# A new order of work within each batch step of a mixture, attention and routed feed-forward kernel

**Profile.** How to read it: one execution, slowest core, us unless ns; L and a number is a source line. 1 busy time by engine, 2 the same in 40 slices (tenths; PEclk the granted TensorE clock), 3 DMA queues, 4 the chain that set the end, 5 groups by cost and what they waited for, 6 DMA issues and landing times.

```text
span 288.2 us, 4672 instructions
## 1 busy us (share of the span) xinstructions
PE 212.7 (74%) x1343; PEld 176.9 (61%) x1344; DVE 214.1 (74%) x373; ACT 115.6 (40%) x239; POOL 189.6 (66%) x108
## 2 busy tenths in 40 slices
PE   7699997997899899899889563050500489999960
PEld 3587786885787787778769422030300489899960
DVE  4797797797997979979979989859484226566640
ACT  5543446445545465375362320110010055556630
POOL 1044470799997997988979859903772006677772
PEclk9999999999999999999999965555555559999995
DMA  6984225003233033033000095000237321333300
GB/s 201 346 300 148 80 76 146 1 6 117 98 111 109 0 109 111 1 109 113 1 2 0 17 406 234 0 0 28 106 113 208 92 62 46 98 89 94 86 24 0
DMA packets 14245, 28.04 MB, mean 97 GB/s; under 512 B 2303, under 2 KB 8193, under 8 KB 14224
## 3 DMA queue, kind: packets, MB, share of 16 engines
q1 hardware_dynamic: 12000, 23.87, 25.7%
q0 software_dynamic: 1504, 3.23, 3.4%
q10 hardware_dynamic: 720, 0.68, 0.9%
HBM read 23.32 MB, written 4.91 MB: 98 GB/s over the span
## 4 chain that ended last, share of the span: by engine, by line
POOL 39%; issue 26%; DVE 13%; PE 9%; DMA 7%; SPq 2%; ACT 2%; ACTq 1%; POOLq 1%; DVEq 0%
POOL pv_prod L376 21%; POOL gu_lo L356 7%; POOL out L407 6%; POOL pv_prod L415 3%; POOL qk_prod L366 2%; DMA pv_prod<-slot_dram 2%; DVE mixed L967 2%; PE gu_bank L732 2%; DMA gu<-in_experts 1%; DMA slot_dram<-empty 1%; DVE score L946 1%; DVE hid L822 1%; PE x L663 1%; PE x L743 1%; DMA cb<-in_cond 1%
## 5 line engine op out<-in xcount | busy, mean ns | idle before, releaser
L575 PE MATMUL gu_bank<-xt_hi,gu_hi 128*128 128x256 f32 x192 | 60.8, 317 | 7.2 <-DVE hid L822 4.3
L366 POOL TENSOR_TENSOR qk_prod<-qkv 128x2048 f32<-128x2048 f32 x8 | 36.5, 4566 | 28.1 <-ACT qkv L481 28.1
L576 PE MATMUL gu_bank<-xt_lo,gu_hi 128*128 128x256 f32 x192 | 53.5, 279 | 0.0
L577 PE MATMUL gu_bank<-xt_hi,gu_lo 128*128 128x256 f32 x192 | 53.4, 278 | 0.0
L590 PE MATMUL y_bank<-hid,down 128*128 128x256 f32 x192 | 49.0, 379 | 0.0
L448 ACT ACTIVATE gelu<-gu_bank 128x512 f32<-128x512 f32 x48 | 28.7, 597 | 46.1 <-PE gu_bank L577 46.0
L822 DVE SCALAR_TENSOR_TENSOR hid<-gu_bank,weight,gelu 128x512 f32<-128x512 f32 x48 | 35.6, 744 | 15.2 <-ACT gelu L448 15.1
L575 PEld LDWEIGHTS gu_bank<-xt_hi,gu_hi 128*128 128x128 f32 x192 | 36.3, 189 | 11.7 <-issue 6.6
L967 DVE TENSOR_REDUCE mixed<-pv_prod 128x128 f32<-128x2048 f32 x16 | 36.3, 2277 | 0.9 <-POOL pv_prod L376 0.8
L356 POOL TENSOR_TENSOR gu_lo<-gu,gu_hi 128x1024 fp32r<-128x1024 f32 x14 | 33.4, 2385 | 5.4 <-ACT gu_hi L442 5.4
L590 PEld LDWEIGHTS y_bank<-hid,down 128*128 128x128 f32 x192 | 33.8, 189 | 4.7
(11 more groups left out here) (156 smaller groups left out, 355.5 us busy)
## 6 DMA issues: line engine op xcount, KB each, us to landing
gu<-in_experts SPq DMA_DIRECT2D x14, 512.0 KB, 3.6
fw<-in_ffn SPq DMA_DIRECT2D x8, 578.0 KB, 7.1
down<-in_experts SPq DMA_DIRECT2D x17, 256.0 KB, 3.7
pv_prod<-slot_dram SPq DMA_DIRECT2D x23, 133.0 KB, 2.1
gu<-in_experts SPq DMA_DIRECT2D x6, 256.0 KB, 4.3
c<-in_consts SPq DMA_DIRECT2D x1, 903.5 KB, 7.2
xt<-in_x_t SPq DMA_DIRECT2D x1, 896.0 KB, 7.1
slot_dram<-empty SPq DMA_DIRECT2D x5, 133.0 KB, 3.6
```

What stands on the lines that cost most here:

```text
L366: nc.gpsimd.tensor_tensor(qk_prod[:, 1], q.unsqueeze(2).broadcast_to([128, NH, NH, DH]), k.unsqueeze(1).broadcast_to([128, NH, NH, DH]), A ...
L575: pe.matmul(o, gu_hi[i][:, a:a + 128], xt_hi[:, cols], start=True, stop=False)
L576: pe.matmul(o, gu_hi[i][:, a:a + 128], xt_lo[:, cols], start=False, stop=False)
L577: last = pe.matmul(o, gu_lo[i][:, a:a + 128], xt_hi[:, cols], start=False, stop=True)
```

**Starting point.**

| what | value |
|---|---|
| median of 3 runs | 290.05 us (289.91 to 294.55) |
| profiled execution: its time, its span | 290.06 us, 288.2 us |
| busy over the span: TensorE, VectorE, GpSimd, ScalarE | 74%, 74%, 66%, 40% |
| GpSimd: one product of 128x2048, one low part of 128x1024 | 4.55 us, 2.39 us |
| VectorE: one sum of 128x2048, one hidden unit | 2.28 us, 0.74 us |
| GpSimd's products of q and k for batches 4 and 6 start at | 110.55 us and 150.79 us |
| last hidden unit of batch 7 starts at | 161.89 us |
| the 16 scatters on GpSimd | 198.63 us to 218.74 us |
| first tile's rows of the last part arrive | 227.80 us |

**Task.**

```python
# per batch b: top-2 of softmax(cond_8[b]) weights experts e, a shared expert has weight 1
y = sum(w[e] * (gelu(x @ gate[e]) * (x @ up[e])) @ down[e])
# attention among the 16 heads (h, g) of one token, Dh = 8
q = y @ Wq + bq
k, v = split((y @ Wdown + bdown) @ Wup + bup)
att = softmax(einsum('bthd,btgd->bthg', q, k) / sqrt(Dh))
x1 = x + einsum('bthg,btgd->bthd', att, v) @ Wout + bout
# LoRA by cond_8, then top-1 routing of each token
t = x1 @ W_base.T + b_base + 2 * lora(x1, cond_8)
logits = t @ switch_w + switch_b
r = argmax(softmax(logits))
out = x1 + max(softmax(logits)) * (gelu(t @ w1[r] + b1[r]) @ w2[r] + b2[r])
```

**Modification.** The steps of all engines get another order: ScalarE takes y first and the exponential after the second unit; q/k/v is made as two separate halves (tile 1, then tile 0), and their copies are taken in the opposite order; GpSimd does one low part and the values of tile 1 of batch n-2 ahead of the product of q and k; VectorE sums the scores of tile 1 one step later, and x1 and token rows come one step later (`has(n, 4)`). In the first batches the experts are chosen from the logits, ahead of the softmax; the constants are loaded in two parts behind the first experts; the splitting of the rest of x goes from VectorE to ScalarE and GpSimd; the bias pieces are spread between the units. Routing has two groups in place of three, and the slots of the first come behind the last sums. `WARM_UP` goes from 16 to 12.

```diff
-ROUTES = ((0, TT - 4), (TT - 4, TT - 2), (TT - 2, TT))
+ROUTES = ((0, TT - 4), (TT - 4, TT))
...
-WARM_UP = 16
+WARM_UP = 12
...
-FIELDS = [("cond_rows", B), ("wdown_t", D), ("up", 3 * D), ("bdown", 3), ("wout", D), ("bout", 1),
-          ("wbase", D), ("base", D), ("bbase", 3), ("lora_a", D), ("lora_b", D), ("lora_bt", D),
-          ("ident", D), ("switch_w", E), ("switch_b", E), ("one", 3), ("pick", 3),
+FIELDS = [("wdown_t", D), ("up", 3 * D), ("bdown", 3), ("bbase", 3), ("lora_bt", D), ("ident", D), ("switch_w", E),
+          ("switch_b", E), ("one", 3), ("pick", 3),
+          ("cond_rows", B), ("wout", D), ("bout", 1), ("wbase", D), ("base", D), ("lora_a", D), ("lora_b", D),
           ("earlier_row", D), ("falling", E), ("region", E), ("ramp", E * TT), ("up_to", E * E), ("slot_tile", OWNED)]
 AT, CONST_W = {}, 0
 for _name, _width in FIELDS:
     AT[_name] = (CONST_W, _width)
     CONST_W += _width
+FOLD_W = AT["cond_rows"][0]
...
-            def gate_up_halves(k, src):
+            def gate_up_half(k, src, half):
                 cols = src.rearrange("p (m w) -> p m w", m=2)
-                sp.dma_start(half_of(gu[k], 0), cols[:, :, 0:256]).then_inc(gu_half_in[k], 16)
-                sp.dma_start(half_of(gu[k], 1), cols[:, :, 256:512]).then_inc(gu_in[k], 16)
-
-            gate_up_halves(2, experts[E, :, 0:2 * F])
+                sp.dma_start(half_of(gu[k], half), cols[:, :, half * 256:half * 256 + 256])\
+                    .then_inc((gu_half_in, gu_in)[half][k], 16)
+
+            gate_up_half(2, experts[E, :, 0:2 * F], 1)
             sp.dma_start(down[4][:], experts[E, :, 2 * F:3 * F]).then_inc(down_in[4], 16)
-            sp.dma_start(c[:], consts).then_inc(const_in, 16)
-            sp.dma_start(wqkv[:, 0:D], wq).then_inc(wq_in, 16)
 
             sp.wait_ge(chosen_done, 1)
 
@@ -293,7 +296,8 @@
                 e = sp.value_load(chosen[0:1, b, k:k + 1], min_val=0, max_val=E - 1)
                 src = experts[bass.ds(e, 1)].rearrange("a p f -> p (a f)")
                 if b == 0:
-                    gate_up_halves(k, src[:, 0:2 * F])
+                    gate_up_half(k, src[:, 0:2 * F], 0)
+                    gate_up_half(k, src[:, 0:2 * F], 1)
                 else:
                     sp.wait_ge(gu_lo_done[k], split_to(b - 1))
                     sp.dma_start(gu[k][:], src[:, 0:2 * F]).then_inc(gu_in[k], 16)
@@ -304,11 +308,14 @@
 
             expert_load(0, 0)
             expert_load(0, 1)
+            sp.dma_start(c[:, 0:FOLD_W], consts[:, 0:FOLD_W]).then_inc(fold_in, 16)
             sp.dma_start(xt[:, S:], x_t[:, S:]).then_inc(x_in[1], 16)
-            sp.dma_start(ids[:], token_ids).then_inc(ids_in, 16)
             sp.wait_ge(chosen_done, 2)
             expert_load(1, 0)
+            sp.dma_start(wqkv[:, 0:D], wq).then_inc(wq_in, 16)
+            sp.dma_start(c[:, FOLD_W:], consts[:, FOLD_W:]).then_inc(const_in, 16)
             expert_load(1, 1)
+            sp.dma_start(ids[:], token_ids).then_inc(ids_in, 16)
             sp.wait_ge(ones_set, 3)
...
-            low_halves(0, 1)
+            def low_rest(i):
+                a, end = X_PARTS[i]
+                pool.wait_ge(rest_hi_done, i)
+                nc.gpsimd.tensor_tensor(xt_lo[:, a:end], xt[:, a:end], xt_hi[:, a:end].bitcast(F32), ALU.subtract)\
+                    .then_inc(rest_lo_done, 1)
...
-                wait(pool, s["pv_done"], 2 * b - 1 + tile)
+                wait(pool, s["pv_done"], 2 * b - tile)
...
             def step(n):
+                if n == 0:
+                    low_halves(0, 1)
+                    low_rest(1)
+                elif n < B:
+                    low(n, 1)
+                if has(n, 2) and n - 2 < B - 1:
+                    values(n - 2, 1)
                 if has(n, 1):
                     prod1(n - 1)
+                if n == 1:
+                    low_rest(2)
+                if n + 1 < B:
+                    low(n + 1, 0)
                 if has(n, 2):
                     values(n - 2, 0)
-                if n + 1 < B:
-                    low(n + 1, 0)
-                if has(n, 2) and n - 2 < B - 1:
-                    values(n - 2, 1)
-                if n + 1 < B:
-                    low(n + 1, 1)
 
...
+            act.dma_start(half_of(gu[2], 0), experts[E, :, 0:2 * F].rearrange("p (m w) -> p m w", m=2)[:, :, 0:256])\
+                .then_inc(gu_half_in[2], 16)
             act.dma_start(xt[:, 0:S], x_t[:, 0:S]).then_inc(x_in[0], 16)
-            act.wait_ge(rt, 2)
-            nc.scalar.activation(r_exp[:], r_exp[:], ACT.Exp).then_inc(r_expd, 1)
...
+            def high_rest(i):
+                a, end = X_PARTS[i]
+                act.wait_ge(x_in[1], 16)
+                nc.scalar.activation(xt_hi[:, a:end], xt[:, a:end], ACT.Copy).then_inc(rest_hi_done, 1)
+
             high_halves(0, 2)
+            act.wait_ge(rt, 2)
+            nc.scalar.activation(r_exp[:], r_exp[:], ACT.Exp).then_inc(r_expd, 1)
 
             def step(n):
                 if has(n, 0):
                     unit(n, 0)
                 if n == 0:
                     high_halves(0, 0)
-                if has(n, 2):
-                    exponential(n - 2)
+                if has(n, 1):
+                    take_y(n - 1)
+                if has(n, 4):
+                    take_rows(n - 4)
+                if has(n, 0) and n > 0:
+                    high(n, 1)
                 if has(n, 0):
                     unit(n, 1)
                 if n == 0:
                     high_halves(0, 1)
+                if has(n, 2):
+                    exponential(n - 2)
+                if n == B + 1:
+                    route_exp(0)
+                if has(n, 0):
+                    unit(n, 2)
                 if has(n, 1):
-                    take_y(n - 1)
-                if has(n, 0):
-                    unit(n, 2)
+                    take_kv0(n - 1)
+                    take_q1(n - 1)
+                if has(n, 0):
+                    unit(n, 3)
+                if has(n, 3):
+                    take_mixed(n - 3)
+                if n == 0:
+                    high_rest(1)
+                if has(n, 0):
+                    unit(n, 4)
                 if n == 0:
                     fold_out()
-                if has(n, 1):
-                    take_qkv(n - 1)
-                if has(n, 0):
-                    unit(n, 3)
+                if has(n, 0):
+                    unit(n, 5)
+                if n == 1:
+                    high_rest(2)
                 if n + 1 < B:
                     high(n + 1, 0)
-                if has(n, 3):
-                    take_mixed(n - 3)
-                if n >= B + 1:
-                    route_exp(n - B - 1)
-                if has(n, 0):
-                    unit(n, 4)
-                if n + 1 < B:
-                    high(n + 1, 1)
-                if has(n, 0):
-                    unit(n, 5)
-                if has(n, 3):
-                    take_rows(n - 3)
 
             pipeline(step)
 
-            route_exp(2)
+            route_exp(1)
...
-            def qkv(b):
+            def qkv1_mm(b):
 
                 if b == 0:
                     pe.wait_ge(wq_in, 16)
@@ -634,12 +669,15 @@
                     pe.wait_ge(eff_done, 3)
                 pe.wait_ge(s["y_read"], b + 1)
                 wait(pe, s["row_read"], b - 2)
+                pe.matmul(x1[:, 0:3 * D], ones_b[0:3, :], bias_rows[:, 0:3 * D], start=True, stop=False)
+                pe.matmul(x1[:, 0:3 * D], y[:, 128:256], wqkv[:], start=False, stop=True).then_inc(s["qkv_mm"], 1)
+
+            def qkv0_mm(b):
+
                 wait(pe, s["prod_done0"], b)
                 wait(pe, s["sub_done"], b)
-                for j, to in ((1, x1), (0, x0)):
-                    pe.matmul(to[:, 0:3 * D], ones_b[0:3, :], bias_rows[:, 0:3 * D], start=True, stop=False)
-                    pe.matmul(to[:, 0:3 * D], y[:, j * 128:(j + 1) * 128], wqkv[:], start=False, stop=True)\
-                        .then_inc(s["qkv_mm"], 1)
+                pe.matmul(x0[:, 0:3 * D], ones_b[0:3, :], bias_rows[:, 0:3 * D], start=True, stop=False)
+                pe.matmul(x0[:, 0:3 * D], y[:, 0:128], wqkv[:], start=False, stop=True).then_inc(s["qkv_mm"], 1)
 
...
             def step(n):
                 if has(n, 0):
-                    if n < 4:
-                        pe.wait_ge(x_lo_done, (1, 2, 2, 3)[n])
+                    if n == 0:
+                        pe.wait_ge(x_lo_done, 1)
+                    if n == 1:
+                        pe.wait_ge(rest_lo_done, 1)
+                    if n == 3:
+                        pe.wait_ge(rest_lo_done, 2)
                     gate_up(n, 0)
                 if has(n, 1):
                     down_proj(n - 1, NU - 2)
+                    down_proj(n - 1, NU - 1)
+                if has(n, 4):
+                    token_rows(n - 4)
                 if has(n, 0):
                     gate_up(n, 1)
                 if has(n, 1):
```

(235 more changed lines are left out.)

10 lines of the change are left out of this document (5 added, 5 removed).

**Outcome.** The kernel now needs 2.5% less time.

The changed kernel took 283.1 us (median of 4 runs, 282.56 to 284.38) against 290 us before: 0.975 times the time before, with a 95% interval of 0.971 to 0.980. Of the four runs of the kernel before, two took 289.91 and 290.05 us and two, in a slower state, 294.55 and 295.9 us; the ratio is that of the fast ones. The profiled execution took 284.38 us, the longest of its four, with a span of 282.5 us.

A forecast was written before the change was run, and what follows sets the result against it. Up to the gathered feed-forward part no single engine was taken as the bound: GpSimd, TensorE and VectorE work about 18 us of a 20 us step and wait for each other. 290 - 5.5 - 5 - 1 = 278.5 us, range 272 to 286.5 us.

The forecast's parts named there:

- the steps: Steps per batch: GpSimd's wait for q/k/v and TensorE's for x1 go, about 19 us a step, 5.5 us less in all.
- the first batch: First batch's hidden units: about 2 us each, so the sixth starts near 21 us, not 26.12 us; 5 us less.
- the end: Last sums and routing: clearing comes several us earlier, but the sixteen scatters then set the end; 1 us less.
- The forecast's way to a loss: Values wait for later score sums, period at least 20 us; later weights cancel first-batch gain, scatters 4 us late: 293 us.

**Why the time fell by 7 us and not by 11.5 us.**

The kernel went from 290 us to 283.1 us (0.975 times). The main cause is the shorter step per batch, from 20.12 to 18.01 us. The two profiled executions differ by 5.7 us, less than the medians, as that of the changed kernel was the longest of its four. In them the five steps from batch 2 to batch 7 took 88.8 us instead of 98.6 us, 9.8 us less. The start gave 5.1 us of that back, mainly by one VectorE instruction that stood still beside a GpSimd instruction. The forecast was 278.5 us, from three terms: 5.5 us for the steps, 5 us for the first batch, 1 us for the end. Two of them missed in opposite directions, the steps by 4.3 us too little and the start by 10.1 us too much, so that the total came out within 5 us is in part luck.

**The steps: right in direction, mis-sized.** The forecast said that the waits of GpSimd for q/k/v (1.8 us) and of TensorE for x1 (1.25 us) go, and allowed 1.1 us a step, 5.5 us in all, since three engines above 90% "will not interlock without loss". They did interlock, almost without loss: with all orders changed GpSimd and TensorE were busy 20.00 of 20 us and VectorE 19.89 us. The step is bounded by work, 18 us on each of three engines. That bound was in the profile before, and the loss that was allowed for had no row behind it. The forecast's way to a loss, in which exponential and values wait for a score sum taken a step later, did not happen: between 78 and 152 us ScalarE waited 0.7 us a step for the scores before, and has no such wait after.

**The reason of the old step was named only in part.** It was a loop over VectorE: 18 us of work, and 1.95 us idle ahead of the second hidden unit. The timelines of VectorE and ScalarE before show it:

```profile
105.10 0.69 DVE L953 TENSOR_TENSOR score<-score,x 128x512 f32<-128x512 f32 x1
105.70 0.74 DVE L822 SCALAR_TENSOR_TENSOR hid<-gu_bank,weight,gelu 128x512 f32<-128x512 f32 x1
108.39 0.75 DVE L822 SCALAR_TENSOR_TENSOR hid<-gu_bank,weight,gelu 128x512 f32<-128x512 f32 x1 [1.95 <-ACT gelu L448]
```

```profile
105.82 0.63 ACT L463 ACTIVATE prob<-score 128x512 f32<-128x512 f32 x1 [0.70 <-DVE score L953]
106.47 1.28 ACT L448 ACT_TABLE_LOAD   x1
107.76 0.60 ACT L448 ACTIVATE gelu<-gu_bank 128x512 f32<-128x512 f32 x1
```

The gelu stood behind the subtraction, the exponential and a table load. With the exponential alone put back ahead of the second gelu, the changed kernel took 304.4 us (a step of 21.8 us). But it is not the whole cause: moved behind gelu and y in the kernel before, with nothing else changed, it gave only 287.6 us (19.5 us), since the 3.2 us of exponential and two table loads then delayed the q/k/v copy. GpSimd's wait for that copy fell only from 1.8 to 1.3 us a step, so it was at most in part a result of VectorE's loop. That copy may be late only if GpSimd has the values ahead of its product. With the product put ahead of the values again the changed kernel took 299.5 us (19.0 us a step, more in the steps of batches 2 and 3 and behind batch 7). With x1 and token rows one step earlier again it took 296.2 us (20.5 us). So the three orders are one change. With one of them undone, the five steps from batch 2 to batch 7 took 104.3, 98.6 and 100.1 us, against 98.6 us in the original and 88.8 us with all three: each undone alone loses the whole gain. These three kernels took longer than the original also because each still has the start that lost 5 us. What the last two would give alone, or as a pair, was not tried.

The Trainium skill, "ScalarE: Activation LUTs", section "What ACT_TABLE_LOAD costs", puts a table load at about 1.28 us and adds a drain of about 1.38 us to every switch of table set. The load agrees with the rows (1.28 us). The drain does not show here: in the ScalarE rows above the next instruction starts 0.01 us behind the table load of the gelu, and the measured number is the one to use.

**The start: wrong.** The forecast took 5 us off the first batch, because its sixth hidden unit stood at 26.12 us behind bias pieces and x splits. That unit did come 3.2 us earlier (22.89 us), but the first unit of batch 1, which followed it at once before (26.82 us), came only 1.1 us earlier (25.70 us): TensorE had gone on while VectorE was held up (busy 6.41 of the 7 us from 20 to 27 us), so the sixth unit was the wrong milestone. Then batch 1 lost more. From its first unit to that of batch 2 went 20.5 us before and 26.8 us after. The bias piece with its scratch row in SBUF took 4.70 us, beside a GpSimd product of 4.53 us; TensorE fell idle for 5.2 us and then ran at half clock (granted 0.50 up to 45 us). With only this scratch row moved to PSUM, as the kernel before has it, the piece took 0.35 us, batch 1 took 20.7 us, and the kernel 279.8 us. Even so the first unit of batch 2 came 1.7 us earlier than before, not 5 us. That 1.7 us is uncertain, as the start varies between executions: in a kernel whose order is that of the original up to batch 2 it came at 52.19 us, in the original at 47.35 us. The loss in batch 1 stands clear of this, since the same gap of 8.5 us between the third and fourth units shows in all four profiled kernels with the scratch row in SBUF, against 4.2 us with it in PSUM. The forecast's way to a loss also held that the first batch's gain is lost, but to late weights; the scratch row alone brought 6.1 us of batch 1 back. What the other changes of the start gave (expert choice, constants in two parts, `WARM_UP`) was not tried one by one.

The Trainium skill, "SBUF — State Buffer", section "Who interferes with whom", says that "A DVE instruction with two SBUF inputs contends with a GpSimd instruction that reads SBUF", and that issue order decides which of the two blocks. The rows agree on the contention, 4.70 us beside 4.53 us with two SBUF inputs and 0.35 us with one. They do not show the order: the two starts are listed 0.02 us apart, VectorE's first (33.52 and 33.54 us). By that rule the new tensor `bias_spare` in the diff could have been priced ahead, as an estimate, at one product of GpSimd, 4.5 us, if the two met.

**The end: right in mechanism, the number by luck.** 1 us was forecast, and 1.0 us came. As forecast, the clearing went forward by 11 us and left the chain, and the scatters took its place. That took 2.8 us off the way from the first scatter to the first rows of the last part. But the scatters came 2.7 us later behind the first unit of batch 7 than before, since they wait for the last sums and the slots. The two cancel. Most of the 1.0 us is 0.9 us in the last part, of which the forecast said nothing and whose cause stays open.

**What to carry to other kernels.**

When every engine waits a little in a pipeline, add up the work of each per step: the largest sum bounds what an order can reach. Here that bound was reached, so a loss should be taken off it only with a row that shows one. Look for the loop that sets the period by an engine whose work and one wait make up the whole period, but expect others close behind it: shortening this one wait alone, from 1.95 to 0.9 us, gave 0.6 us of the 2.1 us a step. A block such as an exponential between two table loads has to stand where its followers have other work ready. When scratch rows change their memory, look for a VectorE instruction that gets a second SBUF input beside a long GpSimd instruction.

**What the hardware showed.**

- A VectorE instruction on 3 partitions by 136 elements stood still for a whole GpSimd instruction, 4.70 us in place of 0.35 us. The kernel before has it too, in its first batch: the low part of x (128x512, two SBUF inputs) took 2.76 us beside a GpSimd subtraction from 20.16 to 22.78 us, where the larger one of 128x1280 took 1.49 us alone:

```profile
20.12 0.41 DVE L786 CAST xt_hi<-xt 128x512 fp32r<-128x512 f32 x1
20.56 2.76 DVE L788 TENSOR_TENSOR xt_lo<-xt,xt_hi 128x512 fp32r<-128x512 f32 x1
```

```profile
20.16 2.62 POOL L356 TENSOR_TENSOR gu_lo<-gu,gu_hi 128x1024 fp32r<-128x1024 f32 x1 [3.94 <-ACT gu_hi L442]
```

- A copy with one SBUF input can stand still as well. In the original kernel with only the exponential moved behind gelu and y, the cast of 128x512 started 0.22 us behind a GpSimd instruction and took 2.50 us. In the original it started 0.04 us ahead of GpSimd's (the rows above) and took 0.41 us. So a small shift of the start moved 2.1 us:

```profile
21.82 2.50 DVE L786 CAST xt_hi<-xt 128x512 fp32r<-128x512 f32 x1
24.36 2.72 DVE L788 TENSOR_TENSOR xt_lo<-xt,xt_hi 128x512 fp32r<-128x512 f32 x1
```

```profile
21.60 4.93 POOL L356 TENSOR_TENSOR gu_lo<-gu,gu_hi 128x1024 fp32r<-128x1024 f32 x2 [3.74 <-ACT gu_hi L442]
```

- In the changed kernel TensorE's granted clock was 1.00 from 33 to 36 us, 0.94 from 36 to 39 us and 0.50 (1.2 GHz) from 39 to 45 us, with TensorE idle from 36.3 to 41.5 us; from 45 to 48 us it was 0.92. With the scratch row in PSUM it stayed at 1.00 (2.4 GHz) from 33 to 48 us.
